# Feed-forward hidden layer: 1024-row units in two neighbouring PSUM banks

## The diff under test

The first two groups keep their units of 512 rows. From the second pair of groups on, a unit takes both groups of a pair and one chunk: 1024 rows in two neighbouring banks, for silu, copy, product and maximum alike. The chunk of 64 columns stays as it is. The 77 units behind the first pair become 42, of which 35 are wide. The sizes of the rings in halves of 512 stay, but for the copies' (three to four); a wide piece takes two neighbouring places. A signal of its own tells that the gate product is ready, and the gate's banks are waited for apart from the up's. VectorE's maximum comes two units behind instead of four in the wide part. GpSimd takes every second chunk, beginning with the first in even pairs. Rounding of the next pair follows the units of chunks 0 and 2.

```diff
-UNITS = [(g, j) for pair in range(NALL // 2) for g, chunks in ((2 * pair, IC - 1), (2 * pair + 1, IC)) for j in range(chunks)]
+UNITS = [((g,), j) for g in range(2) for j in range(IC - 1)] + [((0, 1), IC - 1)]
+UNITS += [((2 * pair, 2 * pair + 1), j) for pair in range(1, NALL // 2) for j in range(IC)]
+OWN_UNITS = 2 * (IC - 1) + 1
+def wide(n):
+    groups, j = UNITS[n]
+    return len(groups) == 2 and j < IC - 1
+def places(size, units):
+    at, before, owner, free = {}, {}, [None] * size, 0
+    for n in units:
+        w = 2 if wide(n) else 1
+        free = (free + (free % 2 if w == 2 else 0)) % size
+        at[n] = free
+        before[n] = sorted({owner[p] for p in range(free, free + w)} - {None})
+        owner[free:free + w] = [n] * w
+        free = (free + w) % size
+    return at, before
...
-        XQ, NB, SILU, UP, PROD, EARLY, BEHIND, WARMING, KEEPING = 4, 4, 6, 3, 6, 3, 4, 8, 4
+        XQ, NB, SILU, UP, PROD, EARLY, WARMING, KEEPING = 4, 4, 6, 4, 6, 3, 8, 4
-        BY_POOL = [n for n in range(U) if n % 2 == 1]
+        BY_POOL = [n for n, (groups, j) in enumerate(UNITS) if (n % 2 == 1 if n < OWN_UNITS else (j + groups[0] // 2) % 2 == 0)]
+        BANK, BANK_BEFORE = places(NB, range(U))
+        SILU_AT, SILU_BEFORE = places(SILU, range(U))
+        PROD_AT, PROD_BEFORE = places(PROD, range(OWN_UNITS, U))
+        UP_AT, UP_BEFORE = places(UP, BY_POOL)
+        ROUND_AFTER = {1: EARLY}
+        for n, (groups, j) in enumerate(UNITS):
+            if wide(n) and j in (0, 2) and groups[1] + 1 < NALL:
+                ROUND_AFTER[n] = groups[1] + 1 + j // 2
...
-        pg = [m.ps(f"pg{i}", [P, HR]) for i in range(NB)]
-        pu = [m.ps(f"pu{i}", [P, HR]) for i in range(NB)]
+        pg, pu = m.ps("pg", [P, NB, HR]), m.ps("pu", [P, NB, HR])
...
 # tensor
-                if n >= NB:
-                    if n - NB in BY_POOL:
-                        pe.wait_ge(up_ready, BY_POOL.index(n - NB) + 1)
-                    else:
-                        product_done(pe, n - NB)
+                for v, ps in enumerate((pg, pu)):
+                    for b in BANK_BEFORE[n]:
+                        if v == 0:
+                            pe.wait_ge(silu_ready, b + 1)
+                        elif b in BY_POOL:
+                            pe.wait_ge(up_ready, BY_POOL.index(b) + 1)
+                        else:
+                            product_done(pe, b)
+                    if j < IC - 1:
+                        for cc in range(C):
+                            for i, g in enumerate(groups):
+                                last = nc.tensor.matmul(ps[:, BANK[n] + i, :], k["wgt"][:, v, cc, j * P:(j + 1) * P],
+                                                        xq[:, g % XQ, cc, :], start=(cc == 0), stop=(cc == C - 1))
...
+                    last.then_inc(prod_ready if v else gate_ready, 1)
...
 # vector
-            for pair in range(NALL // 2):
-                c.add(nc.vector.memset(part[:, IC - 1, 2 * pair:2 * pair + 1], 0.0))
-            for n, (g, j) in enumerate(UNITS):
+            c.do(nc.vector.memset(part[:, :, :], 0.0))
+            done = 0
+            for n in range(U):
                 if n not in BY_POOL:
                     product(n)
-                if n >= BEHIND:
-                    largest(n - BEHIND)
-                if j == 2 and g + EARLY in WHOLE_BY_DVE:
-                    whole(g + EARLY)
+                while done <= n - (4 if n < OWN_UNITS else 2):
+                    largest(done)
+                    done += 1
+                if ROUND_AFTER.get(n - 1) in WHOLE_BY_DVE:
+                    whole(ROUND_AFTER[n - 1])
```

More of the change, by code:

```diff
@@ L745, in hidden @@
         jmax = m.sb("jmax", [P, IC])
-        wide = m.sb("wide", [P, P])
+        spread = m.sb("wide", [P, P])
         col = m.sb("col", [P, 8])
-        pg = [m.ps(f"pg{i}", [P, HR]) for i in range(NB)]
-        pu = [m.ps(f"pu{i}", [P, HR]) for i in range(NB)]
+        pg, pu = m.ps("pg", [P, NB, HR]), m.ps("pu", [P, NB, HR])
+        gate_ready = m.sem("gate_ready")
         wide_ready = m.sem("wide_ready")
@@ L766, in hidden, with piece @@
         block = ctx.enter_context(nc.Block())
-        last_unit = {g: max(n for n, (h, j) in enumerate(UNITS) if h == g or (h == g + 1 and j == IC - 1 and h % 2)) for g in range(NALL)}
+        last_unit = {g: max(n for n, (groups, j) in enumerate(UNITS) if g in groups) for g in range(NALL)}
+        def piece(ring, at, n):
+            flat = ring.rearrange("p n r -> p (n r)")
+            return flat[:, at[n] * HR:(at[n] + (2 if wide(n) else 1)) * HR]
         def tile(n):
[L771 to L775, removed]
+            groups, j = UNITS[n]
+            if n >= OWN_UNITS:
+                return piece(prod, PROD_AT, n)
+            return k["own"][:, j, groups[0] * HR:(groups[0] + 1) * HR]
         def product_done(eng, n):
@@ L815, in _ @@
             for n in range(U):
-                g, j = UNITS[n]
                 if n in BY_POOL:
-                    b = BY_POOL.index(n)
-                    pool.wait_ge(up_ready, b + 1)
+                    pool.wait_ge(up_ready, BY_POOL.index(n) + 1)
                     pool.wait_ge(silu_ready, n + 1)
[L821 to L825, removed]
+                    if n >= OWN_UNITS and PROD_BEFORE[n]:
+                        pool.wait_ge(max_ready, PROD_BEFORE[n][-1] + 1)
+                    pool.tensor_tensor(tile(n), piece(up, UP_AT, n), piece(silu, SILU_AT, n), ALU.mult).then_inc(hid_pool, 1)
+                if ROUND_AFTER.get(n) in WHOLE_BY_POOL:
+                    round_by_pool(ROUND_AFTER[n])
         @block.tensor
@@ L829, in _ @@
             pe.wait_ge(wide_ready, 1)
-            nc.tensor.transpose(pg[0][:, 0:P], wide[:, :], k["ident"][:, :]).then_inc(turned, 1)
+            nc.tensor.transpose(pg[:, 0, 0:P], spread[:, :], k["ident"][:, :]).then_inc(turned, 1)
             for n in range(WARMING):
-                last = nc.tensor.matmul(pu[0][:, :], k["wgt"][:, 0, 0, 0:P], k["wgt"][:, 0, 0, 0:HR], start=True, stop=True)
+                last = nc.tensor.matmul(pu[:, 0, :], k["wgt"][:, 0, 0, 0:P], k["wgt"][:, 0, 0, 0:HR], start=True, stop=True)
             last.then_inc(warm, 1)
@@ L836, in _ @@
             pe.wait_ge(scale_ready, 1)
-            for n, (g, j) in enumerate(UNITS):
+            for n, (groups, j) in enumerate(UNITS):
                 if j == 0:
-                    whole_done(pe, g)
-                if n >= NB:
-                    if n - NB in BY_POOL:
-                        pe.wait_ge(up_ready, BY_POOL.index(n - NB) + 1)
-                    else:
-                        product_done(pe, n - NB)
[L845 to L849, removed]
-                        else:
[L851 to L854, removed]
+                    for g in groups:
+                        whole_done(pe, g)
+                for v, ps in enumerate((pg, pu)):
[11 more added lines that the diff above has]
+                                                        xq[:, g % XQ, cc, :], start=(cc == 0), stop=(cc == C - 1))
+                    else:
+                        for cc in range(C):
+                            for half, g in enumerate(groups):
+                                last = nc.tensor.matmul(ps[half * LAST:(half + 1) * LAST, BANK[n], :], k["wgt"][:, v, cc, j * P:j * P + LAST],
+                                                        xq[:, g % XQ, cc, :], start=(cc == 0), stop=(cc == C - 1))
+                    last.then_inc(prod_ready if v else gate_ready, 1)
@@ L885, in _ @@
             act.wait_ge(wx_ready, 1)
[L886 to L890, removed]
-                if n in BY_POOL:
[L892 to L897, removed]
+            for n, (groups, j) in enumerate(UNITS):
+                act.wait_ge(gate_ready, n + 1)
+                for b in SILU_BEFORE[n]:
+                    product_done(act, b)
+                nc.scalar.activation(piece(silu, SILU_AT, n), piece(pg, BANK, n), ACT.Silu, scale=k["wxscale"][:, j:j + 1]).then_inc(silu_ready, 1)
+                if n in BY_POOL:
+                    act.wait_ge(prod_ready, n + 1)
+                    if UP_BEFORE[n]:
+                        act.wait_ge(hid_pool, BY_POOL.index(UP_BEFORE[n][-1]) + 1)
+                    nc.scalar.activation(piece(up, UP_AT, n), piece(pu, BANK, n), ACT.Copy).then_inc(up_ready, 1)
+                if ROUND_AFTER.get(n) in WHOLE_BY_DVE:
+                    round_to(ROUND_AFTER[n])
         @block.vector
@@ L901, in _ @@
             c = Chain(dve, dve_step)
-            everywhere = Everywhere(nc, dve, c, k["ident"][:, :], wide[:, :], pg[0][:, 0:P], col, wide_ready, turned)
+            everywhere = Everywhere(nc, dve, c, k["ident"][:, :], spread[:, :], pg[:, 0, 0:P], col, wide_ready, turned)
             everywhere.vector(0, k["rmax"][:, :])
@@ L926, in product @@
                 dve.wait_ge(silu_ready, n + 1)
-                if n >= PROD:
-                    dve.wait_ge(max_ready, n - PROD + 1)
```

(23 more changed lines are left out.)

## The computation

```
hs  = scan: h = tanh(h * leak + sigmoid(h @ Wh.T + z_t @ Wz.T + b) * z_t)          # 128 batches, 64 steps, width 256
xq  = round(hs / s) * s,  s = sigmoid(clip) * max|hs| / 127                        # one scale for all 8192 rows
hid = silu(xq @ w_gate.T) * (xq @ w_up.T)                                          # 704 columns
x   = x + (round(hid / t) * t) @ w_down.T,  t = sigmoid(clip) * max|hid| / 127     # one scale for all rows
x   = x + mx_linear(attention_mlp(x, cond))
```

## Baseline

| | us |
|---|---|
| median of 3 runs (lowest, highest) | 452.42 (452.14, 452.43) |
| profiled execution: its time | 453.06 |
| profiled execution: span of the slowest core | 451.2 |
| first gate product, start | 187.1 |
| last silu, start | 272.1 |
| second transpose behind the layer, start | 278.2 |

### Its profile

One profiled execution on the slowest core, in us unless ns is written; L12 is line 12 of the kernel. 1 busy time (PEld: TensorE's weight loads), 2 busy tenths in 40 slices (PEclk: granted clock), 3 DMA queues, 4 the chain that ended last, 5 costly groups with the idle time before them and its releaser, 6 DMA issues. The chain is left out here.

```text
span 451.2 us, 8609 instructions; the slowest of 8 cores (446.3 to 451.2 us)
## 1 busy us (share of the span) xinstructions
PE 383.9 (85%) x2649; PEld 268.8 (60%) x2659; DVE 345.7 (77%) x907; ACT 254.0 (56%) x737; POOL 250.1 (55%) x471
## 2 busy tenths in 40 slices
PE   4989999999999997799999894755988777887785
PEld 4878778888998996233333341422545566754464
DVE  2466688887667566489999998597598798999883
ACT  1343333444444333899899983314437787787861
POOL 2444467877665444089999972465351441364670
PEclk9999999999999999899999996766889998999899
DMA  7996222223331000670000000039000000000002
GB/s 186 285 296 183 71 70 72 56 51 104 112 102 59 2 1 0 129 154 1 1 0 2 1 0 0 1 80 184 16 1 1 3 2 1 1 2 0 0 28 69
DMA packets 21873, 26.26 MB, mean 58 GB/s; under 512 B 2593, under 2 KB 17186, under 8 KB 21826
## 3 DMA queue, kind: packets, MB, share of 16 engines
q1 hardware_dynamic: 21552, 25.70, 21.9%
q10 hardware_dynamic: 274, 0.00, 0.0%
HBM read 24.55 MB, written 1.15 MB: 57 GB/s over the span
## 5 line engine op out<-in xcount | busy, mean ns | idle before, releaser
L337 PE MATMUL s_gsum<-k_hs,k_w0t 128*128 128x128 f32 x512 | 79.9, 293 | 0.0
L323 PE MATMUL s_gsum<-k_hs,k_w0t 128*128 128x128 f32 x504 | 73.0, 288 | 3.4 <-ACT k_hs L440 3.2
L323 PEld LDWEIGHTS s_gsum<-k_hs,k_w0t 128*128 128x128 f32 x504 | 61.1, 191 | 20.1 <-ACT k_hs L440 19.3
L337 PEld LDWEIGHTS s_gsum<-k_hs,k_w0t 128*128 128x128 f32 x512 | 68.9, 196 | 1.6
L437 ACT ACTIVATE s_gate<-s_gsum 128x128 f32<-128x128 f32 x128 | 32.1, 277 | 61.0 <-PE s_gsum L323 60.9
L499 POOL TENSOR_SCALAR s_hleak<-k_hs,k_leak 128x128 f32<-128x128 f32 x126 | 50.4, 409 | 21.8 <-ACT k_hs L440 19.7
L440 ACT ACTIVATE k_hs<-s_total 128x128 f32<-128x128 f32 x128 | 34.6, 304 | 49.1 <-DVE s_total L668 48.0
L890 ACT ACTIVATE k_rows<-a_pg,k_wxscale 128x512 f32<-128x512 f32 x88 | 58.9, 697 | 4.5 <-PE a_pu L848 3.2
L448 DVE TENSOR_TENSOR s_drive<-s_gate,k_hs 128x128 f32<-128x128 f32 x64 | 18.9, 296 | 49.7 <-ACT s_gate L437 42.9
L448 POOL TENSOR_TENSOR s_drive<-s_gate,k_hs 128x128 f32<-128x128 f32 x64 | 29.3, 457 | 48.6 <-ACT s_gate L437 36.3
L668 DVE TENSOR_TENSOR s_total<-s_drive,s_hleak 128x128 f32<-128x128 f32 x128 | 50.8, 434 | 2.8 <-DVE s_drive L448 0.4
(11 more groups left out here) (365 smaller groups left out, 745.7 us busy)
## 6 DMA issues: line engine op xcount, KB each, us to landing
k_hs<-in_x_turned_dram SPq DMA_DIRECT2D x16, 512.0 KB, 4.7
k_rows<-g_rows SPq DMA_DIRECT2D x12, 512.0 KB, 12.1
s_wada<-in_L_cond_w_ada_dram SPq DMA_DIRECT2D x1, 1536.0 KB, 10.7
k_rows<-in_L_cond_w_f_dram SPq DMA_DIRECT2D x1, 1024.0 KB, 12.0
k_rows<-n_L_cond_w_f_turned_dram SPq DMA_DIRECT2D x1, 1024.0 KB, 7.3
k_xm<-in_x_own_dram SPq DMA_DIRECT2D x1, 1024.0 KB, 7.0
out_dram<-t_qbd SPq DMA_DIRECT2D x4, 256.0 KB, 2.3
k_rows<-in_L_ffn_w_down_dram SPq DMA_DIRECT2D x1, 704.0 KB, 17.5
```

The lines of the kernel that those rows point to most:

```text
L323: last = nc.tensor.matmul(gsum[t % 2][c][:, 0:P], k["w0t"][:, kc, c * P:(c + 1) * P], state_in(t, kc), start=False, stop=(kc == C - 1))
L337: nc.tensor.matmul(gsum[t % 2][c][:, 0:P], k["w0t"][:, C + kc, c * P:(c + 1) * P], x_step(t, kc), start=False, stop=False)
```

## Forecast, written ahead of the run

VectorE was taken to bound the unit loop by little, busy 19.66 of 20 us. The forecast was 452.4 - 4.2 (wide passes) + 1.8 (coarser coupling) = 450.0 us, between 446.8 and 454.0.

## Timing with the edit

Run time went up by 1.4%.

| | before | after |
|---|---|---|
| median (lowest, highest), us | 452.43 (452.14, 452.63) | 459.38 (457.59, 481.17) |
| profiled execution: time / span of the slowest core, us | 453.06 / 451.2 | 457.59 / 455.5 |
| first gate product, start, us | 187.1 | 185.9 |
| second transpose behind the layer, start, us | 278.2 | 283.0 |
| the seven pairs behind the first, us | 74.2 | 80.8 |

The ratio of the times is 1.0139, with a 95% interval of 1.0113 to 1.0165: 6.3 us slower. (The run of 481.17 us had the cores of one die at a lower clock and is not in the ratio.) The last line of the table is read from TensorE's timeline of the slowest core, from the narrow unit that ends the first pair to the one that ends the last. The loss lies there. (The profiled execution as a whole is 4.5 us longer, as its layer began 1.2 us earlier.)

A forecast was written before the change was run, and what follows sets the result against it.

The forecast's parts named there:

- the sum: Whole-kernel time: 452.4 us before, less 4.2 saved by wide passes, plus 1.8 for coarser coupling, giving 450.0 us.
- What bounds the loop: In the unit loop VectorE binds by little: busy 19.66 of 20 us, GpSimd 19.33, ScalarE 18.87, TensorE 18.66.
- The saving of a wide pass: In VectorE's passes over 1024 elements: at most 0.08 us saved each, 0.6 a pair, 4.2 us over seven pairs.
- The price of coarser coupling: In the ring of products, VectorE waits on GpSimd's wide products and roundings: about 0.25 us a pair, 1.8 in all.
- The prediction's cap of 5 us, from TensorE: In the unit loop TensorE does the same products with 7% idle time, capping the gain near 5 us.
- The strongest way to the other side: Ten roundings each make VectorE wait 1.5 us; 15 less 4.2, half caught up: about 456 us; slower had 0.22.

## Looking back

### Why the prediction was wrong

The prediction said 450.0 us, 2.4 us faster; the time rose by 6.3 us (1.39%), beyond the range, in the other direction. The main cause is two waits at the pair starts that the sum did not have: with both taken away the ratio to the kernel before falls from 1.0139 to 1.0001.

**What bounds the loop** was read rightly for the kernel before: VectorE, busy for 19.66 of 20 us, with GpSimd, ScalarE and TensorE close behind.

**The saving of a wide pass** was put at 0.08 us at most, and the sum took this most, 4.2 us in all. Two narrow maxima in a row take 1.26 us and one takes 0.674, so each costs 0.59 and two cost 1.18. Three wide maxima in a row took 3.46 us and one takes 1.21, so each further one costs (3.46 - 1.21) / 2 = 1.13 us. That is 0.05 to 0.06 us a pass, 0.4 a pair, some 2.9 us in seven pairs as an estimate from these rows. What failed here was the yardstick: a cast of 1024 elements at 1.18 us, which was slowed by GpSimd's work beside it (0.68 us where GpSimd stood idle at its start). The Trainium skill, page "VectorE: DVE Perf Modes", section "The TRN2 errata — SBUF-src ops pay a fixed extra latency per instruction", gives (N + 151) / 0.96 ns for an fp32 tensor_tensor addition, by which 512 elements would take an estimated 0.69 us and 1024 an estimated 1.22. The trace agrees for VectorE's products (0.679 and 1.224). But an instruction that follows at once costs less than its duration (0.59 of 0.674, 1.13 of 1.21): what can be saved is the difference in the distance of starts, not in the durations.

**The price of coarser coupling** was put at 1.8 us, for VectorE waiting on GpSimd's products in the ring of products. This is the step that turned the result round. That wait became shorter (0.5 us in 67, from 2.0). The costly waits were two others, which the sum put at nothing:

- Silu waits for its own ring. The prediction counted the units of the ring of products only. The ring of silu kept its size in bytes too, so it fell from six units to three. At every second pair start the place that silu needs is freed by a product that takes GpSimd 2.4 us and stands behind 2.3 us of rounding. ScalarE stood up to 2.1 us there. A fourth wide place for silu alone brought the ratio from 1.0139 to 1.0055.
- TensorE waits for the pair's second group. Before, a group's cast came two and a half groups ahead of its use; a wide unit needs both groups at once, and the cast behind chunk 2 was done after TensorE had finished the pair. TensorE stood 1.15 us at each of the three other pair starts, and on seven of eight cores its granted clock over 205 to 272 us fell to 0.95 to 0.97. Putting the cast one unit earlier, alone, brought the ratio to 1.0058, with the clock at 1.00 on every core.

With both edits the ratio is 1.0001 (0.9987 to 1.0016): these two waits, with the slower clock that follows them, make up 1.38 of the 1.39%. This is shown by taking them away. That their prices nearly add up (0.84 and 0.81% alone) fits waits that stand at alternate pair starts.

The clock has a share of its own, which the prediction did not have. In the changed kernel the seven wide pairs took 77.5 us on the one core whose clock stayed at 1.00 in this stretch and 80.8 on the slowest, against 74.2 before. So, as an estimate from these two cores, half of the 6.6 us lost there is waiting at full clock, and the other half goes with the fallen clock. With the cast alone moved ahead they took 76.5 to 77.3, hardly less than those 77.5: what the slowest core got back was largely its clock, as ScalarE's waits for GpSimd's products grew from 5.8 to 10.4 us in 67.

**Why nothing is gained even then.** With both edits VectorE was busy for 63.7 to 64.0 us between 205 and 272 us on the eight cores, against 64.9 to 65.0 before. So only about 1 us of its work went, and it stands idle instead: the seven pairs take 74.2 to 75.2 us, where they took 73.9 to 74.3 before. What holds them there is not shown. The prediction's cap of 5 us, from TensorE, fits: without any rounding the narrow kernel had TensorE busy for 20.00 of 20 us and took 68.6 us for the seven pairs, 5.6 us less. The wide kernel without rounding took 71.2, with TensorE waiting once a pair, 0.2 us, for a product of VectorE to free one of the two wide places in PSUM. So in these two traces the coarser units themselves cost about 2.6 us, between 1.6 and 3.0 whichever cores are compared. In the whole time the wide kernel was 0.26% above the narrow one, with intervals that overlap, so the size is not settled, and that it eats the 2.9 us is argued, not shown.

**The strongest way to the other side**, 456 us by roundings that delay GpSimd, named the right culprit and the wrong victim: GpSimd's lateness reached ScalarE through the silu ring, not VectorE through the maxima, and the rounding that ScalarE and VectorE make cost as much again. (GpSimd makes nine roundings in the wide part, not ten; this changes that sum by less than 1 us.)

### What to carry to other kernels

When tiles double and buffers keep their bytes, every ring halves in units: list for each ring who frees a place, how long that engine can be away with other work, and whether the remaining units cover it. Joining two pieces into one unit also joins their deadlines, so whatever prepares them has to move ahead with the first. What a larger instruction saves is the difference in the distance of starts, measured on runs of the same instruction, and it is worth no more than the gap to the next engine.

### What the runs showed of the hardware

- A cast of VectorE from int8 to bf16, 1024 elements a partition, took 0.68 us where GpSimd stood idle at its start and 1.18 to 1.40 us where GpSimd was at work. The GpSimd product that ran beside the cast took 2.65 to 2.80 us instead of 2.37. The Trainium skill, page "GPSIMD Engine Reference", section "1. Specifications", says that GpSimd shares its SBUF interfaces with VectorE and contends with some of VectorE's instructions. The trace agrees for this cast.
- In the changed kernel TensorE of the slowest core stood still three times for 0.63 to 0.64 us and, four products later, for 1.15 us more. Behind two of the three its products of 512 columns started 0.43 us apart for some 3 us, twice the 0.215 of the other stretches (1.2 instead of 2.4 GHz); behind the first they did not. The seven wide pairs took 77.5 us on the one core whose granted clock was 1.00 from 205 to 272 us, 78.5 to 79.1 on the four with 0.97 and 79.4 to 80.8 on the three with 0.95. So halts of about a microsecond were followed by a slower clock on most cores, and this came with 1.0 to 3.3 us more.
